# Layer norms by halves of the tokens at the stage boundaries; MLPs, heads and attention begin with batch 0; all exponential steps in the heads

### What is the reference?

```python
# block 0 (tanh gelu), and block 3 with four experts in place of the MLP
x = x + gate_msa * attention(modulate(layernorm(x), shift_msa, scale_msa))
x = x + gate_mlp * mlp(modulate(layernorm(x), shift_mlp, scale_mlp))
# block 1: the same form, exact gelu, but each token's own heads attend to one another
attn = softmax(einsum('nthd,ntkd->nthk', q * scale, k)); out = einsum('nthk,ntkd->nthd', attn, v)
out = out.transpose(0, 2, 1, 3).reshape(n, t, d)
# block 2: rotation in a subspace
U, _ = qr(P)                         # 144 x 64
R = expm(A)                          # A skew-symmetric 64 x 64, from silu(cond) @ W.T + b
x = x + einsum('btd,nd->btn', z @ R - z, U)      # z = x @ U
# block 3's MLP: four experts, the two best by gate_logits = xf @ w_gate, softmax of the two
moe = sum over experts e of cw[:, e] * (gelu(xf @ w1[e] + b1[e]) @ w2[e] + b2[e])
```

### Which lines change?

The statistics, the square root, the normalisation, the transposes and the modulation of half 1 follow those of half 0 one by one, behind the first work of the next stage on half 0. In the MLPs half 1 is transposed after the second hidden block of batch 0; in the attentions it is transposed in unit 0; in the heads after the first four value products. At these places half 1 uses banks 6 and 7. The first generator group stands between batch 0 and batch 1 of layer 0's MLP; the router's logits of layer 2 stand behind batch 0 of expert 0. Layer 1's entrance takes half 0's transposes ahead of the second generator group. The heads take all 28 exponential steps, five per tile at j = 3 to 6 and four at j = 7 and 8, and the MLP of layer 1 none. After the rotation the statistics of half 0 stand between the additions of half 0 and half 1.

```diff
@@ -77,18 +77,12 @@
 LEVELS = 6
 MID_END = 2 * LEVELS + 2
 MID_BACK = 5
-PER_TILE = 4
+EXPM_SLOTS = [0, 0, 0, 5, 5, 5, 5, 4, 4]
 
 
 def expm_steps(j):
 
-    return list(range(PER_TILE * (j - 3), PER_TILE * (j - 2))) if j >= 3 else []
-
-
-def mlp_expm(n, b, m):
-
-    step = PER_TILE * (T - 2) + m
-    return [step] if n == 1 and b == 0 and step < TAYLOR + NSQ else []
+    return list(range(sum(EXPM_SLOTS[:j]), sum(EXPM_SLOTS[:j + 1])))
 
 
 LOW_PIECES = 3
@@ -106,7 +100,8 @@
 
 
 assert MID_END == MID_BACK + 2 * 4 + 1
-assert TAYLOR + NSQ <= PER_TILE * (T - 2) + 5
+assert TAYLOR + NSQ == sum(EXPM_SLOTS)
+LN_MLP = [2, 5, 9]
 
...
@@ -472,14 +467,15 @@
 
                 for half in halves:
                     pe.wait_ge(xe_dup, 2 * s + half + 1)
-                    o = claim(("tA", s, half), 2 * half)
+                    k = 6 if half and s in [3] + LN_MLP else 2 * half
+                    o = claim(("tA", s, half), k)
                     for j in range(4):
                         last = pe.transpose(o[:, j * 128:(j + 1) * 128], xe[:, 4 * half + j, 0:128], ident[:])
-                    last.then_inc(filled[2 * half], 1)
-                    o = claim(("tB", s, half), 2 * half + 1)
+                    last.then_inc(filled[k], 1)
+                    o = claim(("tB", s, half), k + 1)
                     for j in range(4):
                         last = pe.transpose(o[0:96, j * 128:(j + 1) * 128], xe[:, 4 * half + j, 128:224], ident[:])
-                    last.then_inc(filled[2 * half + 1], 1)
+                    last.then_inc(filled[k + 1], 1)
 
 
             gram()
...
@@ -566,10 +562,21 @@
                     c = W1C + e * FF + c0
                     pe.matmul(o[0:w, :], WAs[n][:, c:c + w], tA[:, b * L:(b + 1) * L], start=True, stop=False)
                     tail_mm(o[0:w, :], WBs[n][:, c:c + w], tB[:, b * L:(b + 1) * L]).then_inc(filled[k], 1)
-                    for step in mlp_expm(n, b, m):
-                        exponential(step)
                     if n == 1 and b == 1:
                         mid(m)
+                    if e == 0 and b == 0 and m == 1:
+                        to_features(s, [1])
+
+            def logits(s):
+
+                n = NL - 1
+                o = claim("logits", 7)
+                for tt in range(T):
+                    ready(s, tt // 4)
+                    tok = slice(tt * 128, (tt + 1) * 128)
+                    pe.matmul(o[:, tt * E:(tt + 1) * E], tA[:, tok], WAs[n][:, GC:GC + E], start=True, stop=False)
+                    last = tail_mm(o[:, tt * E:(tt + 1) * E], tB[:, tok], WBs[n][:, GC:GC + E])
+                last.then_inc(filled[7], 1)
 
             def back(n, e, b):
 
@@ -646,6 +653,8 @@
                             qk_mm(n, s, g + 1, part == 1)
                         if maxima:
                             mx_mm(n, *maxima, 2 * half + 1)
+                    if u == 0:
+                        to_features(s, [1])
                     if u < T // 2:
                         value_mm(n, s, u)
                     if n == 0 and u == 4:
@@ -656,10 +665,10 @@
 
             for n in range(NL):
                 s = [0, 3, 7][n]
+                if n:
+                    to_features(s, [0])
                 if n == 1:
                     generators(1)
-                if n:
-                    to_features(s)
                 if n == 0:
                     gate_vectors(0)
                 pe.wait_ge(wa_in[n], 16)
@@ -685,23 +695,17 @@
                 if n != 1:
                     pe.wait_ge(wb_done, (2, None, 4 + LOW_PIECES)[n])
                 token_major(("proj", n), s + 1, lambda b, n=n: WAs[n][:, PC:PC + C], lambda b, n=n: WBs[n][:, PC:PC + C], C, [4, 5, 6, 7])
-                if n == 0:
-                    generators(0)
-                to_features(s + 2)
-                if n == NL - 1:
-                    o = claim("logits", 7)
-                    for tt in range(T):
-                        ready(s + 2, tt // 4)
-                        tok = slice(tt * 128, (tt + 1) * 128)
-                        pe.matmul(o[:, tt * E:(tt + 1) * E], tA[:, tok], WAs[n][:, GC:GC + E], start=True, stop=False)
-                        last = tail_mm(o[:, tt * E:(tt + 1) * E], tB[:, tok], WBs[n][:, GC:GC + E])
-                    last.then_inc(filled[7], 1)
+                to_features(s + 2, [0])
                 if n < 2:
                     pe.wait_ge(ones_set, n + 1)
                 pe.wait_ge(w2_in[n], 16)
                 for e in range(E if n == NL - 1 else 1):
                     for b in range(B):
                         hidden(n, e, b, s + 2)
+                        if n == 0 and b == 0:
+                            generators(0)
+                        if n == NL - 1 and e == 0 and b == 0:
+                            logits(s + 2)
                         if b == 1:
...
@@ -936,14 +940,20 @@
                 copies = rows[:, :, 160:224].rearrange("p t (k c) -> p t k c", k=2)[:, :, :, 0:TAIL]
                 dve.tensor_copy(copies, rows[:, :, 128:C].unsqueeze(2).broadcast_to([128, 4, 2, TAIL])).then_inc(xe_dup, 1)
 
+            def reciprocal_root(half):
+
+                norms[0] += 1
+                span = slice(4 * half, 4 * half + 4)
+                r, d, v = rstd[:, span], dev[:, span], vare[:, span]
+                dve.wait_ge(rstd_done, norms[0])
+                then(dve.reciprocal(r, d))
+                then(dve.scalar_tensor_tensor(d, r, -0.5, r, ALU.mult, ALU.mult))
+                then(dve.tensor_tensor(d, d, v, ALU.mult))
+                then(dve.scalar_tensor_tensor(r, d, 1.5, r, ALU.add, ALU.mult))
+
             def normalise(half):
-                if half == 0:
-                    norms[0] += 1
-                    dve.wait_ge(rstd_done, norms[0])
-                    then(dve.reciprocal(rstd[:], dev[:]))
-                    then(dve.scalar_tensor_tensor(dev[:], rstd[:], -0.5, rstd[:], ALU.mult, ALU.mult))
-                    then(dve.tensor_tensor(dev[:], dev[:], vare[:], ALU.mult))
-                    then(dve.scalar_tensor_tensor(rstd[:], dev[:], 1.5, rstd[:], ALU.add, ALU.mult))
+
+                reciprocal_root(half)
                 for tt in range(4 * half, 4 * half + 4):
                     ins = dve.tensor_scalar(xe[:, tt, 0:C], x[:, tt, :], mv[:, tt, 0:1], rstd[:, tt:tt + 1],
...
@@ -987,12 +997,11 @@
 
             dve.wait_ge(x_in, 16)
             statistics(0)
-            statistics(1)
             normalise(0)
-            normalise(1)
             low_tail_weights(0, slice(0, PC), 1)
             ada_vectors(0)
-            mains(0, 0, 0)
+            mains(0, 0, 0, [0])
+            statistics(1)
             dve.wait_ge(tables_in, 48)
 
             def residual(name, n, which, half):
@@ -1043,8 +1052,9 @@
                 dve.tensor_copy(mt[:, i % 2, 27::32], mhi[:, i % 2, :].bitcast(F32)).then_inc(mt_done, 1)
                 dve.tensor_tensor(mt[:, i % 2, 28::32], m, mhi[:, i % 2, :].bitcast(F32), ALU.subtract).then_inc(mt_done, 1)
 
-            def attention(n):
+            def attention(n, s):
                 split(n, 0, 1)
+                normalise(1)
                 split(n, 0, 0)
                 for u in range(UNITS + SCORES_AFTER + 2):
                     g, part = divmod(u, 4)
@@ -1067,6 +1077,8 @@
                         for c in range(GR):
                             dve.wait_ge(empty(("mx", n, g, 3, c)), use[("mx", n, g, 3, c)][1])
                         max_rows(g)
+                    if u == 0:
+                        mains(s, n, 0, [1])
                     if n == 0 and u == 4:
...
@@ -1095,6 +1107,8 @@
                                            k.unsqueeze(1).broadcast_to([128, H, H, D]), ALU.mult))
 
                 for j in range(T + 1):
+                    if j == 1:
+                        mains(3, 1, 0, [1])
                     if j == 3:
                         exponential_start()
                     if j < T:
@@ -1120,6 +1134,7 @@
                     if j >= 1:
                         dve.wait_ge(hp_done, t1 + 1)
                         dve.tensor_reduce(hden[:, t1], S1, AX.X, ALU.add)
+                    exponentials(j, 2)
                     if j >= 1:
                         pv = prod[2].rearrange("p (h d k) -> p h d k", h=H, d=D)
                         vv = psum[:, t1 % 4, C:2 * C].rearrange("p (d k) -> p d k", d=D)
@@ -1128,16 +1143,17 @@
 
                         dve.tensor_tensor(pv, S1.unsqueeze(2).broadcast_to([128, H, D, H]),
                                           vv.unsqueeze(1).broadcast_to([128, H, D, H]), ALU.mult).then_inc(empty(("hqkv", t1)), 1)
-                    exponentials(j, 2)
+                    exponentials(j, 3)
                     if j >= 1:
                         evacuated(dve, ("hqkv", t1))
                         dve.reciprocal(hden[:, t1], hden[:, t1])
                         dve.tensor_reduce(hO[:, t1, :].rearrange("p (h d) -> p h d", h=H), pv, AX.X, ALU.add).then_inc(ho_done, 1)
```

(112 more changed lines are left out.)

### What did one profiled run look like?

The page is one execution under the profiler, slowest core; times in us unless marked ns, Lnnn a source line. Parts: engine busy times, 40 slices in busy tenths (PEclk is TensorE's granted clock), DMA queues, the critical chain, the costliest instruction groups (busy, mean ns, idle before and its releaser), DMA issues.

```text
span 695.8 us, 8286 instructions
## 1 busy us (share of the span) xinstructions
PE 535.0 (77%) x2697; PEld 325.5 (47%) x2697; DVE 450.1 (65%) x931; ACT 307.0 (44%) x438; POOL 284.8 (41%) x654
## 2 busy tenths in 40 slices
PE   4689899999769856332259964789999984899997
PEld 4355445454335534221144744445555433576566
DVE  6484888887081799999883556688888825410013
ACT  2434677776546421012425222357676763513321
POOL 4787858878878788788202000311111100000000
PEclk9798999999999955555568967899999999799999
DMA  8000030000040100000070000000000000000001
GB/s 243 16 7 23 12 118 5 6 5 4 5 154 4 48 2 2 2 1 1 17 257 1 1 0 0 1 0 1 1 0 1 1 1 0 1 1 0 1 0 35
DMA packets 16857, 17.06 MB, mean 25 GB/s; under 512 B 12000, under 2 KB 14800, under 8 KB 16336
## 3 DMA queue, kind: packets, MB, share of 16 engines
q10 hardware_dynamic: 3552, 9.76, 4.4%
q1 hardware_dynamic: 13264, 6.78, 3.7%
HBM read 14.84 MB, written 0.59 MB: 22 GB/s over the span
## 4 chain that ended last, share of the span: by engine, by line
PE 61%; DVE 24%; ACT 7%; issue 5%; DMA 2%; ACTq 1%; DVEq 0%
PE psum L543 9%; PE psum L531 9%; PE psum L567 9%; PE psum L585 8%; PE psum L515 7%; PE psum L356 5%; PE psum L598 4%; DVE nmx L1056 4%; DVE ws L1093 3%; ACT ws L1359 2%; DVE ws L1129 2%; DVE oT L1110 2%; DVE tmp L1135 2%; PE psum L477 1%; DMA ws<-in_skew_tail 1%
## 5 line engine op out<-in xcount | busy, mean ns | idle before, releaser
L1056 DVE TENSOR_REDUCE nmx<-psum 128x1 f32<-128x512 f32 x256 | 173.7, 689 | 44.0 <-PE psum L543 41.7
L1359 ACT ACTIVATE ws<-psum 128x1024 f32<-128x1024 f32 x128 | 130.2, 1023 | 57.3 <-PE psum L515 55.6
L543 PE MATMUL psum<-km,q 128*128 128x512 f32 x256 | 114.3, 456 | 15.2 <-DVE nmx L1056 9.4
L543 PEld LDWEIGHTS psum<-km,q 128*128 128x128 f32 x256 | 49.5, 196 | 85.3 <-DVE nmx L1056 59.2
L515 PE MATMUL psum<-q,km 128*128 128x512 f32 x256 | 81.6, 403 | 5.6 <-DVE xe L1020 4.4
L1501 POOL TENSOR_SCALAR km<-k_tmp,neg_lo 128x512 fp32r<-128x512 f32 x16 | 25.1, 1567 | 134.4 <-DVE k_tmp L1036 133.7
L531 PE MATMUL psum<-ws 128*32 128x512 f32 x512 | 68.2, 604 | 9.0 <-ACT ws L1359 6.6
L356 PE MATMUL psum<-tB,WB 96*128 96x512 f32 (+1 forms) x92 | 71.9, 781 | 0.0
L567 PE MATMUL psum<-tA,WA 128*128 128x512 f32 (+1 forms) x120 | 66.3, 635 | 7.2 <-ACT G L1472 4.6
L1472 ACT ACTIVATE G<-psum 128x512 f32<-128x512 f32 (+1 forms) x60 | 35.6, 596 | 69.6 <-PE psum L356 69.6
L1513 POOL TENSOR_TENSOR inv<-prow,power 64x3 f32<-64x3 f32 x63 | 55.4, 879 | 17.7 <-DMA prow<-gv 13.2
(11 more groups left out here) (230 smaller groups left out, 880.0 us busy)
## 6 DMA issues: line engine op xcount, KB each, us to landing
ws<-in_skew_w ACTq DMA_DIRECT2D x1, 2048.0 KB, 8.1
WA<-in_wa SPq DMA_DIRECT2D x1, 1818.0 KB, 12.6
G<-in_ada ACTq DMA_DIRECT2D x3, 592.0 KB, 5.6
W<-in_w SPq DMA_DIRECT2D x1, 1440.0 KB, 16.2
ws<-in_wb SPq DMA_DIRECT2D x1, 1363.5 KB, 8.8
WA<-in_wa ACTq DMA_DIRECT2D x1, 952.0 KB, 7.5
W<-in_w ACTq DMA_DIRECT2D x2, 360.0 KB, 9.3
W<-in_wb ACTq DMA_DIRECT2D x1, 714.0 KB, 5.3
```

Of the source, the lines that this page charges most:

```text
L543: pe.matmul(o, q1[:, i % 2, qt * 128:(qt + 1) * 128], km[:, i % 3, c, :], start=True, stop=True).then_inc(filled[k], 1)
L1056: dve.tensor_reduce(nmx[:, g % 2, part * 4 + c:part * 4 + c + 1], o, AX.X, ALU.max, negate=True).then_inc(empty(job), 1)
L1359: act.activation(Pb[:, buf], psum[:, 2 * pr:2 * pr + 2, :], ACT.Exp, scale=float(D) ** -0.5).then_inc(empty(job), 1)
```

### How long did it take before?

| what | before |
|---|---|
| median of 3 (lowest to highest) | 705.29 us (701.09 to 707.76) |
| profiled execution, its own time / span | 697.56 / 695.8 us |
| TensorE, VectorE, ScalarE, GpSimd busy | 535.0, 450.1, 307.0, 284.8 us |
| mean granted TensorE clock | 0.875 of full |
| chain that ended last, by engine | PE 61%, DVE 24%, ACT 7%, issue 5%, DMA 2% |

### What happened to the run time?

Run time went up by 1.7%.

The changed kernel takes 714.45 us (median of 4, 707.86 to 716.14) against 703.19 us before (4 executions, 698.12 to 707.76): ratio 1.0173, 95% interval 1.0124 to 1.0222: slower by 1.2 to 2.2%, the outcome that the prediction gave a chance of 0.23. The profiled execution spans 711.5 us, 15.7 us more than the one before; the medians differ by 11.3 us, since the profiled execution before was among the shortest of its kernel.

A forecast was written before the change was run, and what follows sets the result against it. VectorE and TensorE were taken to alternate, TensorE nearly continuous in the MLPs and VectorE in the heads. About 9.3 us of gains against about 9.2 us of losses summed to zero: 705.0 us, range 697 to 712.

The forecast's parts named there:

- a zero sum of 9.3 us of gains and 9.2 us of losses: Whole kernel: gains in two MLPs and two attention entrances cancel losses in layer 0's MLP and the heads, giving 705 us.
- the loss in layer 0's MLP: Layer 0's MLP: first generator group, its banks and transposes enter TensorE's filled stretch, less an earlier start; 4 us lost.
- 2.7 us of earlier start: Layer 0's MLP: the earlier start with half 0 was to offset 2.7 us of the loss there.
- The gains at the attentions' entrances: Attention entrances: 2.5 us gained in the third layer and 1.5 us at the start.
- Layer 2's MLP: Third layer's MLP: starting with batch 0 skips statistics and a normalise, moves logits back, adds transposes; 2.5 us net gain.
- the strongest way to slower: Layer 0's MLP: without generators in the gap TensorE arrives at low clock, and no entrance gains; 712 us; over 1% slower 0.23.
- The rival on the fast side: Third layer: the shorter idle keeps TensorE's clock high; 697 us; chance of over 1% faster 0.22.
- Layer 1's MLP: Second layer's MLP: gains about 2.8 us, since it also loses four exponential steps with their waits.
- The heads: VectorE-bound heads: half 1's modulation and tail subtraction lose nearly 2 us, four more exponential steps with waits some 2.2 us.
- The heads' entrance: Start of the heads: generator copies and DMA issues now precede the first key copies; 1 us lost.

### Why was the prediction wrong?

Predicted were 705 us, a zero sum of 9.3 us of gains and 9.2 us of losses, in a range of 697 to 712 us; measured were 714.45 us against 703.19 us, 1.73% slower. Two steps failed: the loss in layer 0's MLP was sized too small, and most of the gains from starting with half 0 did not come.

**The main cause is the place of the first generator group.** Before, these 4.6 us of TensorE work ran while TensorE waited for VectorE's layer norm; the change puts them between the hidden matmuls of the two batches, in a stretch that TensorE fills. Three pairs of kernels differ in this alone. Moved in the kernel before, the group makes it 711.15 us against 700.0 us (ratio 1.0166, 1.0119 to 1.0214). Put back in the changed kernel, the ratio to the kernel before falls from 1.0173 to 1.0079 (706.63 us). Put back in the changed kernel with whole attention entrances, it takes 714.3 us to 705.04 us.

**The step that failed there.** The prediction had this loss, as "4 us lost": 5.8 us for the group and its banks, 1.2 us for transposes, less "2.7 us of earlier start". Layer 0's MLP lost 6.05 us in the changed kernel. The group itself was not priced too low in its own stretch: it cost 5.3 us, 4.6 us of products and one further wait of 0.75 us. The transposes cost 0.9 us. But the hidden matmuls began only 1.6 us earlier (13.1 us after the projection's first matmul instead of 14.7 us), and the first two blocks of hidden matmuls ran partly at the low clock, which cost 1.45 us that the sum did not have. And in whole kernels the place of the group was worth some 7 to 11 us, more than its own stretch shows.

**What of it is open.** With the group moved alone, the 5.65 us of its stretch are half of the 11 us by which the kernel is slower. In the profile a second 5.3 us lie in layer 0's attention, ahead of anything that was changed. There TensorE fell to the lower of its two clocks behind the small condition-vector products and stood there until about 70 us instead of 61 us; a pair of gate-vector products took 1.33 us instead of 0.75 us. The four profiles with the group moved reach layer 0's projection at 197.3 to 200.7 us, the four with it in its old place at 194.0 to 197.2 us. No run shows whether that is chance in eight single profiles or a real link; only the 5.65 us are shown as a mechanism. With the group and the entrances both put back, the kernel was still 0.68% slower than the one before; that rest was not taken apart.

**The gains at the attentions' entrances did not come** (4 us forecast for the two). With both entrances put back whole in the changed kernel the time was 714.3 us, no change. At the start the first query product stood at 24.90 us against 24.12 us: the layer norm was not what the entrance waited for, since TensorE worked on condition vectors, transposes and gate vectors without a pause until then. What half 1 was spared in front it pays in the ramp, where TensorE takes its transposes ahead of the next scores and VectorE is the engine that the score maxima wait for. The timeline of the changed kernel, then the same maxima before:

```profile
38.21 0.81 DVE L981 TENSOR_SCALAR tA<-psum,mod 128x512 f32<-128x512 f32 x1 [0.23 <-PE psum L473]
38.99 0.78 ACT L1339 ACTIVATE tB<-psum,mod 96x512 fp32r<-96x512 f32 x1 [4.28 <-PE psum L477]
...
39.77 0.77 ACT L1339 ACTIVATE oT<-psum,mod 32x512 f32<-32x512 f32 x1
...
40.58 0.77 DVE L987 TENSOR_TENSOR tB<-oT,tB 32x512 fp32r<-32x512 f32 x1 [1.56 <-ACT oT L1339]
41.37 1.98 DVE L1066 TENSOR_REDUCE nmx<-psum 128x1 f32<-128x512 f32 x3
```

```profile
37.43 1.98 DVE L1056 TENSOR_REDUCE nmx<-psum 128x1 f32<-128x512 f32 x3 [1.23 <-PE psum L543]
```

The maxima at 41.37 us stand behind a subtraction that itself waits 1.56 us for ScalarE; from the end of the maxima ahead of them to their start it is 3.4 us instead of 1.2 us. The Trainium skill, PSUM — Partial Sum Buffer, section Engine vs sequencer instructions, calls the queues of ScalarE, VectorE and GpSimd strictly first in, first out; the trace agrees, no maximum passes the waiting subtraction. In layer 2 the entrance did get shorter (from the rotation's first matmul to the first query product 12.8 us instead of 15.5 us), but the attention behind it grew by 4.1 us. How much of this the split made can't be told: from layer 1's back matmuls to layer 2's projection the three profiles with that entrance split take 197.5 to 197.8 us, the five with it whole 196.4 to 200.2 us.

**Layer 2's MLP: 2.5 us forecast, 0.1 us measured in the profile.** Its start moved 5.0 us forward as the order of work said. But 3.1 us of that are the logits, which only changed places: they stood right ahead of the hidden matmuls and now take 2.65 us behind batch 0. The other 1.9 us went as well. Half 1's transposes, done before while TensorE waited for the modulation, now stand inside (1.0 us), and the low clock cost 2.1 us more, most of it behind the logits, where two blocks took 3.9 us instead of the 2.3 us that batch 1's first two took before; against these, the wait of 0.8 us for a bank between the batches is filled. The pair at the start took 2.05 us, as it had before. With the generators or the exponential steps moved alone, the code of this stretch is that of the kernel before, and it took 33.8 us from projection to back matmuls; against those the 32.1 us of the changed kernel are a gain of 1.7 us. So one profile does not settle the size of this term.

**The clock** was in the prediction as the strongest way to slower: without the group in the gap the first pair at the low clock, and no gains at the entrances, 712 us. Both came, but the reason given for the first does not hold. With the group moved alone the gap was just as empty, and the first pair took 1.10 us; with the group back in the gap of the changed kernel it took 1.74 us. So the slow pair comes with the halves, where only half 0's transposes and then a wait of 2.6 us stand ahead of it. By the timelines, the low clock cost some 3.6 us more than before in the MLPs of layers 0 and 2 (1.45 and 2.1 us). Extra matmuls in the gaps brought the kernel from 714.45 to 710.67 us, after the delay that they cause themselves and not clear of noise, so they set no upper bound on the clock's part. The rival on the fast side, that the shorter idle keeps the clock high in layer 2, failed: the pair took 2.05 us.

**Right or nearly.** Layer 1's MLP: 2.8 us forecast for halves and steps together, 3.06 us measured. That is luck in part: in the kernel before, moving the exponential steps alone made the same stretch 3.55 us shorter, so starting with half 0 added nothing. The heads: 4.2 us forecast (2.2 us for steps, 2 us for modulation), 3.18 us measured, of which the exponential steps alone make 1.3 us and half 1's modulation 1.8 us in its two instructions. The heads' entrance: 1 us forecast, 1.62 us measured, from DMA issues that stand ahead of the first key copies. Together these three lose 4.8 us and win 3.1 us.

**The base.** The profile before, from which the sum was made, has 697.56 us where the medians of the kernel's executions lie at 700 to 705 us, and its stretch from layer 1's back matmuls to layer 2's projection is 3.1 to 3.2 us shorter than with the generators or the exponential steps moved alone, where the instructions are the same. Gains of 1 to 3 us were read off one execution whose own spread is as large.

One point of the change is other than described: half 1 uses banks 6 and 7 in the MLPs and the heads only; in the attentions it keeps banks 2 and 3.

### What carries over to other kernels?

Before splitting a layer norm to feed an engine sooner, list what that engine does in the gap now: work that sits in the gap is free only there. Here the generator group and half 1's transposes were moved into a stretch that TensorE fills, where they cost 5.3 and 1.0 us, and starts that were 1.6 and 5.0 us earlier were gone at the first back matmul. A half put off into an in-order queue also brings its cross-engine waits along; the ramp of an attention, where the maxima wait for VectorE, was a bad place for it here. And compare a sum of 1 to 3 us terms with several executions of the kernel before, not with one.

### What did the runs show of the hardware?

- TensorE fell to the lower of its clocks without a pause that the profile shows. In the changed kernel it was busy throughout 620 to 623 us, from 620.39 us on with logits (moving side of 4 columns, 0.25 to 0.36 us a group), and came out at half clock: the next pair took 2.06 us. Windows of the changed kernel, columns as above:

```profile
620.00:623.00 3.00, 3.00 (x26) 2.85 (x26) 0.00 (x0) 1.87 (x2) 0.00 (x0) 0.99 0.00 0
623.00:626.00 3.00, 3.00 (x6) 1.53 (x6) 2.25 (x10) 0.37 (x2) 0.00 (x0) 0.50 0.00 0
```

With extra 512-column matmuls in the gap ahead of the hidden matmuls, the pair behind the same logits took 1.10 us. The Trainium skill, TensorE: Matmul & The Clock Gate, section Part 1: The HAM clock gate, says that the default state is throttled and activity releases the throttle. The trace agrees for the gaps: half 0's transposes took 1.11 us behind 5.53 us of waiting, and 0.63 us behind the generator products with the group put back. Beyond that it shows the fall behind small matmuls with no gap.
- Executions of the same attention code differ by up to 5.3 us over the first 200 us (194.03 us in the kernel before and 199.34 us with the generators moved alone, at the same instruction), all of it in the ramp, where TensorE's stretch at the low clock from some 54 us on lasted about 7 us in the one and about 17 us in the other. Behind it, four units of layer 0's attention took 16.3 to 16.5 us in all eight profiles.
